# Attention's band mask: from mask matmuls on TensorE to selects on GpSimd

### What is the reference?

```python
def _sparse_mask(n):
    i = jnp.arange(n)[:, None]
    j = jnp.arange(n)[None, :]
    return (j % STRIDE == 0) | (jnp.abs(i - j) <= WINDOW)      # STRIDE 32, WINDOW 64
...
qkv = x @ w_qkv + b_qkv                                        # 16 heads of 8
scores = jnp.einsum('bhid,bhjd->bhij', q, k) * scale
scores = jnp.where(_sparse_mask(n), scores, -jnp.inf)
attn = jax.nn.softmax(scores, axis=-1)
out = jnp.einsum('bhij,bhjd->bhid', attn, v)
...
return out @ w_out + b_out
```

### What was edited?

The mask matmuls of `near` in the heads' part are dropped, and so is their constant; the far constant now leaves out the keys that the band covers. After each head's exponential GpSimd sets what lies outside the band to zero with four `affine_select`, on 384, 384, 64 and 64 elements of each partition, and signals `a_pm`, on which `sums` now waits instead of the exponential. `sums` comes one head later in each group. GpSimd's two splits of the next batch's q and k stand after the selects of heads 3 and 7, ACT's second copy before head 5; both were behind the scores. The second half of the late gathers stands after the selects of batch 0, and the DVE work that rests on them is shifted by one place; at the end of attention the scatters stand behind the selects of the last batch.

```diff
@@ -83,6 +83,7 @@
 
     VA = 16
     SLOTS = 2 * R
+    SUMS_AFTER = 2
     REACH = TB * BAND - 2 * WINDOW
 
     ctx = ExitStack()
@@ -230,7 +231,7 @@
         bqk_sb = tmp("bqk_sb", [P, 2])
         bv_str = tmp("bv_str", [P, G, DH])
         bv_all = tmp("bv_all", [P, NH, DH])
-        consts_b = tmp("consts_b", [P, 2 * BAND + L], bf16)
+        consts_b = tmp("consts_b", [P, BAND + L], bf16)
         qk_p = tmp("qk_p", [P, 2, 3, L], bf16)
         qs = tmp("qs", [P, 2, NH // 2, L], bf16)
         ks = tmp("ks", [P, 2, NH // 2, L], bf16)
@@ -247,14 +248,13 @@
         otn = tmp("otn", [P, G, L])
         scr.close()
         band_q = consts_b[:, 0:BAND]
-        band_k = consts_b[:, BAND:2 * BAND]
-        far_k = consts_b[:, 2 * BAND:]
+        far_k = consts_b[:, BAND:]
 
         wd_flat = wd_sb[:, :, :, :].rearrange("p e c d -> p (e c d)")
         pt = [pt_own[:, i, :] for i in range(SLOTS // 2)] + [wd_flat[:, ts(i, REACH)] for i in range(SLOTS // 2)]
         den_pick = wd_flat[:, SLOTS // 2 * REACH:SLOTS // 2 * REACH + P]
 
-        consts_f = qk_f[:, :, :].rearrange("p c n -> p (c n)")
+        consts_f = qk_f[:, :, :].rearrange("p c n -> p (c n)")[:, 0:BAND + L]
         sorted_x = [nc.dram_tensor(f"sorted_x{c}", (NB * P, D), fp32).ap() for c in range(2)]
         sorted_y = [nc.dram_tensor(f"sorted_y{c}", (NB * P, D), fp32).ap() for c in range(2)]
         b_dram = nc.dram_tensor("b_rows", (2, NS, L), fp32).ap()
@@ -351,6 +351,7 @@
         a_tf = sem("a_tf")
         a_e = sem("a_e")
         a_ef = sem("a_ef")
+        a_pm = sem("a_pm")
         a_pv = sem("a_pv")
         a_ot = sem("a_ot")
         a_dn = sem("a_dn")
@@ -478,7 +479,7 @@
                 loads = [(wqkv_sb[:, :], w_qkv), (bo_row[:, :], att_b_out.rearrange("(a n) -> a n", a=1)),
                          (bqk_sb[:, :], b_qkv[0:2 * D].rearrange("(c p) -> p c", p=P)),
                          (bv_all[:, :, :], bv.rearrange("(a h d) -> a h d", a=1, h=NH).to_broadcast([P, NH, DH])),
-                         (consts_f, att_consts[:, 0:2 * BAND + L])]
+                         (consts_f, att_consts[:, 0:BAND + L])]
                 for r in range(R):
                     loads.append((bv_str[ts(r, 32), :, :],
                                   bv.rearrange("(g r d) -> r g d", g=G, r=R)[r:r + 1].to_broadcast([32, G, DH])))
@@ -514,7 +515,7 @@
 
                 for p in range(2):
                     sp.wait_ge(s_ys[p], 16 * OF_PARITY[p] * 2)
-                sp.dma_start(den_pick, att_consts[:, 2 * BAND + L:]).then_inc(a_w, 16)
+                sp.dma_start(den_pick, att_consts[:, BAND + L:]).then_inc(a_w, 16)
 
                 def stack(b, p):
                     stack_store(b, p)
@@ -690,16 +691,18 @@
                 moe(0)
 
             if "att" in stages:
-                def att_split(b, p):
-
-                    pool.wait_ge(a_sa, 2 * b + 1)
-
-                    if not (isinstance(b, int) and b == 0):
-                        pool.wait_ge(a_mp, 2 * b)
-                    nc.gpsimd.tensor_tensor(qk_r[:, :, :], qk_f[:, :, :], qk_p[:, :, 0, :], ALU.subtract).then_inc(a_sp, 1)
-                    pool.wait_ge(a_sa, 2 * b + 2)
-                    pool.wait_ge(a_sp, 2 * b + 1)
-                    nc.gpsimd.tensor_tensor(qk_p[:, :, 2, :], qk_r[:, :, :], qk_p[:, :, 1, :], ALU.subtract).then_inc(a_sp, 1)
+                def att_split(b, p, parts=(0, 1)):
+
+                    if 0 in parts:
+                        pool.wait_ge(a_sa, 2 * b + 1)
+
+                        if b:
+                            pool.wait_ge(a_mp, 2 * b)
+                        nc.gpsimd.tensor_tensor(qk_r[:, :, :], qk_f[:, :, :], qk_p[:, :, 0, :], ALU.subtract).then_inc(a_sp, 1)
+                    if 1 in parts:
+                        pool.wait_ge(a_sa, 2 * b + 2)
+                        pool.wait_ge(a_sp, 2 * b + 1)
+                        nc.gpsimd.tensor_tensor(qk_p[:, :, 2, :], qk_r[:, :, :], qk_p[:, :, 1, :], ALU.subtract).then_inc(a_sp, 1)
 
                 def att_split_max(b, p):
 
@@ -709,9 +712,28 @@
                     pool.wait_ge(a_mp, 2 * b + 1)
                     nc.gpsimd.tensor_tensor(m_p[:, 2, :], m_r, m_p[:, 1, :], ALU.subtract).then_inc(a_mp, 1)
 
-                def att_next(b, p):
-                    att_split(b, p)
-                    att_split_max(b, p)
+                def att_band(b, h_):
+
+                    pool.wait_ge(a_e, NH * b + h_ + 1)
+                    slot = pt[h_ % SLOTS]
+                    inner = slot[:, WINDOW:REACH - WINDOW].rearrange("p (t z c) -> p t z c", t=TB - 1, z=2)
+                    after = inner[:, :, 1, :]
+                    upto = inner[:, :, 0, :]
+                    for cells, steps, base, sign in ((after, [[0, TB - 1], [1, P]], 0, -1),
+                                                     (upto, [[0, TB - 1], [-1, P]], 0, 1),
+                                                     (slot[:, 0:WINDOW], [[1, WINDOW]], WINDOW, -1),
+                                                     (slot[:, REACH - WINDOW:], [[-1, WINDOW]], 0, 1)):
+                        last = nc.gpsimd.affine_select(out=cells, in_=cells, compare_op=ALU.is_ge, fill=0.0, base=base,
+                                                       pattern=steps, channel_multiplier=sign)
+                    last.then_inc(a_pm, 1)
+
+                def att_bands(b, split, more=True):
+                    for h_ in range(NH):
+                        att_band(b, h_)
+                        if split and h_ in (3, 7):
+                            att_split(b + 1, (b + 1) % 2, (h_ // R,))
+                    if more:
+                        att_split_max(b + 1, (b + 1) % 2)
 
                 pool.wait_ge(a_w, 16 * 9)
                 nc.gpsimd.tensor_copy(consts_b[:, :], consts_f).then_inc(a_cst, 1)
@@ -719,11 +741,11 @@
                 gather(0, 1, range(TH // 2))
                 att_split_max(0, 0)
                 att_split(1, 1)
+                att_bands(0, False, False)
                 gather(0, 1, range(TH // 2, TH))
                 att_split_max(1, 1)
-                with pool.Fori(1, B // 2) as i:
-                    att_next(2 * i, 0)
-                    att_next(2 * i + 1, 1)
+                for b in range(1, B):
+                    att_bands(b, b + 1 < B, b + 1 < B)
                 if stages[-1] == "moe":
                     moe(stages.count("moe") - 1)
                     gather(stages.count("moe") - 1, 1, range(TH))
@@ -943,8 +965,8 @@
                     nc.scalar.activation(pt[h_ % SLOTS],
                                          score[h_ % 2][:, :, :].rearrange("p a b -> p (a b)")[:, WINDOW:TB * BAND - WINDOW],
                                          ACT.Exp).then_inc(a_e, 1)
-                    if h_ >= R + 1 and (h_ - R - 1) % R == 0:
-                        sums((h_ - R - 1) // R)
+                    if h_ >= R + SUMS_AFTER and (h_ - R - SUMS_AFTER) % R == 0:
+                        sums((h_ - R - SUMS_AFTER) // R)
                 sums(G - 1)
 
             for k, stage in enumerate(stages):
@@ -997,16 +1019,19 @@
                             att_xt(b + 2, p)
                         att_split_max(b + 1, 1 - p, i)
                         if more:
-                            att_split(b + 2, p)
+                            att_split(b + 2, p, (0,))
+
+                    def at_heads(b, others={}):
+                        return {5: lambda: att_split(b + 1, 0, (1,)), **others}
 
                     att_step(0, 0, 0)
-                    att_step(1, 1, 1, True, {10: lambda: deviations(k, 1)}, lambda: transposed(k, 1, 6))
+                    att_step(1, 1, 1, True, at_heads(1, {10: lambda: deviations(k, 1)}), lambda: transposed(k, 1, 6))
                     with act.Fori(1, B // 2 - 1) as i:
-                        att_step(2 * i, 0, i)
-                        att_step(2 * i + 1, 1, i + 1)
+                        att_step(2 * i, 0, i, True, at_heads(2 * i))
+                        att_step(2 * i + 1, 1, i + 1, True, at_heads(2 * i + 1))
 
                     follow = k + 1 < len(stages)
-                    att_step(B - 2, 0, B // 2 - 1, False, {10: lambda: deviations(k + 1, 0)} if follow else None,
+                    att_step(B - 2, 0, B // 2 - 1, False, at_heads(B - 2, {10: lambda: deviations(k + 1, 0)} if follow else {}),
                              (lambda: transposed(k + 1, 0, 6)) if follow else None)
                     att_exps(B - 1, 1, {3: lambda: moe_exp(stages[:k].count("moe"), 0)} if follow else None)
 
@@ -1360,16 +1385,12 @@
                     else:
                         pe.wait_ge(a_mx, NH * (b + 1))
                     sc = score[h_ % 2]
-                    for c in range(2):
-                        nc.tensor.matmul(sc[:, 2 * c:2 * c + 2, :], identb[:, :],
-                                         band_k[:, None, :].to_broadcast([P, 2, BAND]), start=True, stop=False,
-                                         skip_group_check=True)
```

(25 more changed lines are left out.)

### Where does the old version spend its time?

How to read it: one execution, slowest core, us unless ns; L and a number is a source line. 1 busy time by engine, 2 the same in 40 slices (tenths; PEclk the granted TensorE clock), 3 DMA queues, 4 the chain that set the end, 5 groups by cost and what they waited for, 6 DMA issues and landing times. The chain is left out here.

```text
span 1925.4 us, 25706 instructions
## 1 busy us (share of the span) xinstructions
PE 1558.0 (81%) x7892; PEld 803.9 (42%) x7917; DVE 1110.8 (58%) x1732; ACT 744.1 (39%) x1159; POOL 673.7 (35%) x473
## 2 busy tenths in 40 slices
PE   4768878878856579979979879889887887999990
PEld 2323323323323256656633324333432444665660
DVE  5688988988987535325356554564565443432341
ACT  3555445445532134435423324324323133443440
POOL 3665665565553803560052101110110060235006
PEclk9789989989977889989988979998998788999995
DMA  8211111111111112231322202202202012122113
GB/s 253 88 66 45 66 67 44 65 66 47 63 49 44 59 53 59 63 88 44 82 53 53 51 1 51 46 7 50 51 15 37 1 40 73 54 67 74 44 41 85
DMA packets 105195, 111.19 MB, mean 58 GB/s; under 512 B 17810, under 2 KB 96148, under 8 KB 100500
## 3 DMA queue, kind: packets, MB, share of 16 engines
q1 hardware_dynamic: 96916, 93.22, 17.0%
q0 software_dynamic: 8192, 16.79, 3.1%
HBM read 77.19 MB, written 32.37 MB: 57 GB/s over the span
## 5 line engine op out<-in xcount | busy, mean ns | idle before, releaser
L619 POOL TENSOR_TENSOR dbu<-u,wd_sb 128x1024 f32<-128x1024 f32 x128 | 301.0, 2354 | 163.0 <-DVE h L1624 161.0
L1122 PE MATMUL score<-hc,ident 128*128 128x512 f32 x512 | 287.0, 689 | 5.6 <-DVE gated L1603 5.6
L1766 DVE TENSOR_TENSOR hid<-sg,score 128x512 f32<-128x512 f32 x156 | 107.2, 687 | 301.9 <-PE score L1179 291.2
L1624 DVE TENSOR_TENSOR_SCAN h<-bank,dbu 128x512 f32<-128x512 f32 x176 | 208.8, 1209 | 41.0 <-POOL dbu L619 35.8
L1889 DVE RECIPROCAL otn<-bank 128x512 f32<-128x512 f32 x32 | 107.4, 3358 | 198.6 <-PE bank L1425 198.6
L841 ACT ACTIVATE bank<-dt,a_neg 128x512 f32<-128x512 f32 x176 | 120.9, 688 | 238.6 <-DVE h L1624 237.3
L1196 PEld LDWEIGHTS bank<-wd_sb,hidT 128*128 128x128 f32 x1248 | 153.0, 193 | 47.9 <-issue 47.6
L673 POOL DMA_INDIRECT xnT<-sorted_y,row x96 | 91.2, 950 | 228.0 <-DMA sorted_y<-y_sb 200.1
L1179 PE MATMUL bank<-wg_sb,xgT 128*128 x312 | 168.2, 622 | 2.5 <-ACT xgT L858 2.5
L1196 PE MATMUL bank<-wd_sb,hidT 128*128 x1248 | 166.7, 277 | 3.3 <-ACT hidT L872 3.3
L1179 PE MATMUL score<-wu_sb,xgT 128*128 x312 | 164.2, 608 | 0.0
(11 more groups left out here) (205 smaller groups left out, 2391.5 us busy)
## 6 DMA issues: line engine op xcount, KB each, us to landing
wd_sb<-b_rows SPq DMA_DIRECT2D x32, 1024.0 KB, 4.7
xg<-sorted_x SPq DMA_DIRECT2D x156, 64.0 KB
sorted_y<-y_sb SPq DMA_DIRECT2D x156, 64.0 KB
qk_parts<-qk_p SPq DMA_DIRECT2D x8, 768.0 KB, 3.7
qs<-qk_parts SPq DMA_DIRECT2D x96, 64.0 KB
ks<-qk_parts SPq DMA_DIRECT2D x96, 64.0 KB
sorted_x<-zeros SPq DMA_DIRECT2D x2, 2496.0 KB, 24.2
wd_sb<-in_L_ffn_Wdown_dram SPq DMA_DIRECT2D x2, 2048.0 KB, 8.0
```

What stands on the lines that cost most here:

```text
L619: nc.gpsimd.tensor_tensor(dbu[:, n % 2, :, :], u[:, p, :, :], b_sb[:, n % (2 * QUAD), None, :].to_broadcast([P, J, L]), ALU.mult).then_inc ...
L1122: mm = nc.tensor.matmul(bank_y[j][:, :], ident[:, :], hc[:, q, j, :], start=(n == 0), stop=(n == NS - 1))
L1624: vec.tensor_tensor_scan(h[:, n % 2, j, :], decay[(J * n + j) % DECAYS][:, :], dbu[:, n % 2, j, :], 0.0, ALU.mult, ALU.add).then_inc(s_h, 1)
L1766: vec.tensor_tensor(hid[:, p, :], sg[:, p, :], bank[2 + p][:, :], ALU.mult).then_inc(s_hd, 1)
```

### How fast was the old version?

| what | us |
|---|---|
| time, median of 3 runs | 1916.42 (1910.38 to 1927.8) |
| the profiled execution's own time | 1927.25 |
| its span in the profile | 1925.4 |
| PE busy in the span | 1558.0 (81%) |
| DVE busy | 1110.8 (58%) |
| ACT busy | 744.1 (39%) |
| GpSimd (POOL) busy | 673.7 (35%) |

### Did it help?

Slower: a run takes 2.4% more time than it did.

The changed kernel took 1967.69 us (median of 4 runs, 1960.75 to 1972.79) against 1918.81 us (median of 4, 1910.38 to 1927.8) for the kernel before: a ratio of 1.0244, 95% interval 1.0191 to 1.0297. It is slower by about 49 us, where no clear change was forecast; the interval lies wholly above 1, and whether the loss is more than 2% it leaves open. (One more run of the kernel before is in this median than in the one ahead of the prediction.)

The account below looks back on a forecast made before the run. The heads' part, bound by PE, was to become bound by GpSimd at about 33.5 us, no gain at full clock. Batch gains and losses and the scatters made about +5 us, less 2 for the clock: 1919 us, range 1896 to 1945.

Parts of the forecast that it names:

- with the landing the next scores may wait 1 to 2 us: In attention's heads, the second split ends some 19 us in; the next batch's scores may wait 1 to 2 us for loads.
- The heads' part becomes bound by GpSimd at about 33.5 us: In each batch's heads, selects and splits take 28.5 us of GpSimd, about 33.5 with start and end: no gain at full clock.
- The price of the selects: On GpSimd in the heads' part, four selects per head were estimated at about 1.5 us, 24 us for 16 heads.
- A somewhat better clock: In the sum for the whole kernel, a somewhat better clock was to take 2 us off about +5 us.
- The scatters behind the last batch's selects, 9 us: At attention's end, the next stage's scatter queues behind selects ending about 28 us into the heads instead of 18: 9 us lost.
- Batch 0 gains 6 and batch 4 gains 4: In attention, batch 0 gains 6 us and batch 4 gains 4, as a low clock no longer sets their length.

### Why was the prediction wrong?

The prediction was 1919 us, range 1896 to 1945, as good as no change; the kernel took 1967.7, 2.4% more. The main cause of the slowdown is that the second split of the next batch's q and k (the subtraction on GpSimd that makes the last of their three bf16 parts, which are then stored and loaded back) was moved behind the selects of head 7, so that the loads land after the heads are over: TensorE stood idle 50.3 us for them in five batches. With the splits alone put back, and all selects kept, the kernel took 1919.35 us (0.9992 of the kernel before, 0.9965 to 1.0018) and had no such wait; with the splits alone moved, in the kernel before, without one select per head, it took 1960.1.

- **The step that failed: "with the landing the next scores may wait 1 to 2 us".** I saw the dependence and mis-sized it: 1 to 2 us in three batches stood against 50.3 us in five. The prediction took the end of the last load's issue, about 13 us after the splits, for nearly the landing. The windows of the kernel before, from the store's issue to the end of the heads, show it was not (stretch, length, busy us of PE, its weight loads, VectorE, ScalarE and GpSimd, then the granted clock, the share of the DMA engines, GB/s):
```profile
1233.10:1245.50 12.40, 12.15 (x89) 4.74 (x88) 1.93 (x1) 8.38 (x11) 0.00 (x0) 1.00 0.54 126
1245.50:1254.50 9.00, 8.75 (x70) 3.65 (x71) 4.65 (x3) 5.15 (x7) 0.00 (x0) 1.00 0.53 92
1254.50:1263.90 9.40, 9.40 (x90) 3.82 (x90) 5.01 (x4) 4.27 (x5) 0.00 (x0) 1.00 0.01 2
```
  The second split was through at 1233.0 and its store issued at 1233.1, 2.1 us into the heads. The share of the DMA engines stays at 0.53 with 92 GB/s for 9.0 us after the last issue at 1245.5, and falls to 0.01 only then. So the loads landed at about 1254.5, 21 us after the split, and the kernel before had 9.4 us to spare before the next scores. The move took 15.6 us (17.7 us into the heads instead of 2.1), which is more than that slack. In the changed kernel the way from split to loaded was 22 us in the batch with a wait of 8.85 us and 27 us in the one with 13.64: 17.7 + 27.0 - 31.1 gives 13.6. The 21 us and the slack of 9.4 could be read before the result, by one row of windows; with the forecast's own 19 us for the split and 33.5 us for the heads the 21 us give a wait of some 7 us a batch. The rest came of heads that were shorter than forecast (31.1 us) and of loads that were slower: 1.57 MB went at 86 GB/s in the batch with the wait of 8.85 us and at 72 GB/s in the one with 13.64. Why the rates differ is open.

  The Trainium skill ("Perfetto Trace Analysis", Summary: the profiler window per engine type) says that the reported window of such a DMA covers lock wait, descriptor generation and the push of semaphores, and that "the actual data movement" is hidden from it. This trace agrees: in the changed kernel the last issue ended at 1193.7, and PE went on at 1206.57.

- **"The heads' part becomes bound by GpSimd at about 33.5 us": wrong in its mechanism.** The price of the selects was nearly right, 1.35 us a head for the 1.5 estimated. But the heads of batch 3, from the end of the output matmuls ahead of them to the end of their last matmul, took 32.6 us before, 31.2 in the changed kernel, 31.0 with the splits put back and 30.7 with all selects left out as well. So the selects set 0.4 us of it (1.1 us in batch 2), and PE's direct waits for them are 2.6 us in all of attention with the splits put back. What PE waits for now is ScalarE: with two score buffers, each next head waits for an exponential. From the timeline of PE of the kernel with the splits put back, and from its waits in attention (`ots` is its copy of the sums; in the kernel before these waits were 12.5 us for exponentials and 0.7 for `ots`):
```profile
1240.32 0.56 PE L1392 MATMUL score<-qs,ks 51*128 51x192 bf16 x4 [1.01 <-ACT pt L965]
...
PE bank L1446 <- ACT ots L952: 23.1, 24, 11.2
PE score L1392 <- ACT pt L965: 18.0, 22, 1.1
PE score L1392 <- ACT wd_sb L965: 15.1, 16, 1.0
PE bank L1415 <- POOL wd_sb L726: 2.6, 8, 0.4
```
  A steady group of four heads went from 8.40 to 7.16 us there, a gain of 1.24 where the matmuls taken away had cost 2.2 (four heads at 0.54).
```profile
1238.08:1245.24 7.16, 5.92 (x58) 2.52 (x57) 4.41 (x2) 4.43 (x6) 5.91 (x17) 1.00 0.58 98
```
  In such a group PE is busy 5.92 us, GpSimd 5.91 and ScalarE 4.43, so no engine is full; PE and ScalarE wait for each other in turn. That a third score buffer or a faster exponential would shorten it is not shown.

- **"A somewhat better clock", 2 us gained: wrong in sign.** The mean granted clock fell from 0.893 to 0.870, and was 0.878 with the splits put back. In the kernel with the splits put back, windows over one batch's heads, with the same columns:
```profile
1223.80:1227.40 3.60, 2.25 (x24) 1.18 (x23) 0.69 (x1) 2.57 (x5) 2.96 (x3) 1.00 0.03 11
1227.40:1231.00 3.60, 2.85 (x21) 1.45 (x21) 0.00 (x0) 3.60 (x5) 3.60 (x12) 0.80 0.64 214
1231.00:1234.00 3.00, 3.00 (x16) 0.99 (x18) 0.00 (x0) 0.95 (x2) 3.00 (x10) 0.50 0.54 94
1234.00:1238.00 4.00, 3.75 (x30) 1.42 (x23) 0.00 (x0) 1.41 (x2) 2.06 (x8) 0.70 0.58 94
```
  PE is busy for 2.25 of 3.60 us as the heads begin, then the clock falls to 0.50 (1.2 GHz) and the second group of heads takes 10.2 us, where the third takes 7.16 and both took 8.4 before. That gives back 1.8 us, half of the 3.5 that the other groups gained; with 0.6 us of waiting for a reciprocal of VectorE at the end, the next scores begin 31.6 us after the last output matmul where it was 32.6. The kernel before held 1.00 all through such a batch with PE busy 32.25 of 32.90 us. The Trainium skill ("TensorE: Matmul & The Clock Gate", What's actually happening) puts it that "the default state is throttled, and activity releases the throttle", which goes with these rows. With all selects left out the clock falls in the same place (0.50 from 1224 to 1228 in the heads of batch 3), so the selects are not what drops it. That the lighter start of the heads drops it was not tried alone.

- **The scatters behind the last batch's selects, 9 us: right in mechanism, too small.** It was 14.4 us (25.4 against 11.0), and with all selects left out it was 11.1 again. In the changed kernel routing was done at 1584.0, and the first scatter went out at 1601.2, behind the last select. I had the scatters start 28 us after the heads began instead of 18. They started 32 us after instead of 14, as the kernel before shows (its heads began at about 1535.7):
```profile
1549.51 1.01 POOL L639 DMA_INDIRECT sorted_x<-xna_early,row  x1 [26.44 <-DVE expert L1737]
```
  Of these 18 us 14.4 reached TensorE; the others were made up between the last scatter and the first matmul, 7.2 us before and 3.3 after.

- **"Batch 0 gains 6 and batch 4 gains 4": near in size, in part by luck.** With the splits put back these were 7.0 and 6.0 us, and batch 6 gained 6.6 where I had nothing; batches 2, 3 and 5 moved by about 1 us or less. In the heads of batch 0 the granted clock was as low as before (0.80 against 0.79), but PE was busy only 27.4 us of 32.7, against 39.1 of 39.8. For batch 4 the low clock is read from one profiled execution: I read its heads as 38 us, and they took 41.9 at 0.80; in the kernel before with only the splits moved, which has the same matmuls, they ran at 1.00 and took 33.9. Whether other executions of the kernel before have it is not shown, and so neither is the gain in a typical run. Together with batch 6 that is the 19 us that attention is shorter in the profile of that kernel (600.8 to 581.9 us), of which the scatters take 14.4 again.

The sum for the changed kernel, from the profiles: attention is 30.0 us longer, which is 50.3 us of waits less 20 us of gain (with the splits put back the gain was 18.9); 14.4 us are lost at the scatters; and it began attention 2.9 us later. Together that is 47.3 us; the spans differ by 45.6, so the last stage was 1.7 us shorter.

### What carries over to other kernels?

Work that feeds a transfer has a deadline, and the deadline is the consumer's start minus the whole way to the landing. Before moving such work, read the slack from the share of the DMA engines in windows after the last issue, not from the end of the issue. Filling gaps of a shared engine (GpSimd here) needs the producers of transfers, splits and scatters both, ahead of work whose result is only consumed on the core. And taking matmuls off a part where TensorE is busy nearly all the time pays only down to the next chain, here the waits for the exponentials with two score buffers, which gave 1.24 us a group for 2.2 us of matmuls.

### What did the runs show of the hardware?

- The 24 loads of 64 KB each ran at 79 GB/s in the changed kernel once its issues had ended (1193.7 to 1205) and at 92 GB/s in the kernel before (1245.5 to 1254.5), though the engines were only about half busy. The DMA view of the changed kernel over the loads of one batch (queue: packets, MB, share of 16 engines):
```profile
q1 hardware_dynamic: 1728, 1.57, 50.0%
```
  That is 1.57 MB in 1728 packets, about 0.9 KB each, at half the engines' time. The Trainium skill ("DMA: Bandwidth & Descriptors", Bandwidth) calls transfers under 64 KB descriptor-dominated; these are at that edge. No run here varied their size, so what sets the rate is not shown.
- Work on GpSimd beside VectorE slowed some of its products: the one of 128x512 after each reciprocal (L1912 in the changed kernel) took up to 1.06 us in the kernels with selects, its median 0.71 with the splits put back, and at most 0.74 us, median 0.69, with the splits put back and no selects. Selects are not needed for it: in the kernel before with only the splits moved six of these products took 1.19 to 1.20 us, each beside a split of 128x1024 on GpSimd.
